# Sixteen matmuls of zeros around the turn of x, and the second half of unit 0's key projection placed later

## What was changed

TensorE's list gets two matmuls of zeros ahead of the turn of unit 0's x and fourteen behind it; each multiplies a 128x128 by a 128x256 float16 view of `x_inv`, which GpSimd has just set to zero, and writes `ps_o`, which nothing reads before the first selection overwrites it. `x_k.0.1` moves from its place ahead of `x_sel_q.0` to a place behind `x_sel_k.1`, and ScalarE's copy of that half moves ahead of `x_copy_sel.4`.

```diff
     pe="""
-    x_turn.0 x_k.0.0 x_q.0 x_k.0.1 x_sel_q.0 x_sel_k.0 x_sel_k.1 x_sel_q.1 x_sel_k.2 x_sel_k.3 x_sel_q.2
+    zero_warm.2 x_turn.0 zero_warm.14 x_k.0.0 x_q.0 x_sel_q.0 x_sel_k.0 x_sel_k.1 x_k.0.1 x_sel_q.1 x_sel_k.2 x_sel_k.3 x_sel_q.2
...
     act="""
     x_rstd.0 x_norm.0 x_rstd.1 x_copy_turned.0 x_norm.1 x_copy_k.0.0 x_spread_q.0 x_split_ctx.1 x_copy_sel.0
-    x_copy_sel.2 x_copy_sel.4 x_copy_k.0.1 x_exp.0.0 x_copy_sel.6 x_exp.0.1 x_copy_sel.8 x_copy_v.0.0
+    x_copy_sel.2 x_copy_k.0.1 x_copy_sel.4 x_exp.0.0 x_copy_sel.6 x_exp.0.1 x_copy_sel.8 x_copy_v.0.0
...
+            def zero_warm(times):
+                pe.wait_ge(sem["consts_set"], 3)
+                for _ in range(times):
+                    mm(ps_o[:, 0:2 * P], x_inv[:].bitcast(F16)[:, 0:P], x_inv[:].bitcast(F16), start=True, stop=True)
```

More of the change, by code:

```diff
@@ L1021, in f_y @@
                 last.then_inc(sem["y_done"], 1)
-            steps = dict(null_turn=null_turn, null_project=null_project, x_k=x_k,
+            steps = dict(zero_warm=zero_warm, null_turn=null_turn, null_project=null_project, x_k=x_k,
                          x_sel_q=x_sel_q, x_sel_k=x_sel_k,
```

## The program it belongs to

```python
# x: (64, 64, 256), ctx: (64, 256, 256); three layers, each added to x
def xattn(src=ctx, dst=layernorm(x)):          # 16 heads of 16
    q = dst @ Wq.T; k = src @ Wk.T; v = src @ Wv.T
    scores = q k^T (per head) + bias[rel_pos]; masked with -1e9
    return softmax(scores) @ v @ Wo.T
x = x + xattn(ctx, layernorm(x))
x = x + attn(layernorm(x))     # 16 heads of 64, l2-normed q and k, 2 null keys, causal
x = x + moe_ffn(layernorm(x))  # 8 experts with low-rank parts, top 2
```

## Baseline

| | before |
|---|---|
| time, median of 3 | 221.93 us (221.48 to 222.14) |
| time of the profiled execution | 224.33 us |
| its span, core 0, the slowest | 222.5 us |
| spans of the other cores | 217.1 to 220.0 us |
| TensorE busy | 194.0 us (87%) |
| VectorE busy | 154.4 us (69%) |
| ScalarE busy | 147.5 us (66%) |
| GpSimd busy | 59.6 us (27%) |

### Profiler output for the unedited kernel

The page is one execution under the profiler, slowest core; times in us unless marked ns, Lnnn a source line. Parts: engine busy times, 40 slices in busy tenths (PEclk is TensorE's granted clock), DMA queues, the critical chain, the costliest instruction groups (busy, mean ns, idle before and its releaser), DMA issues.

```text
span 222.5 us, 5605 instructions; the slowest of 8 cores (217.1 to 222.5 us)
## 1 busy us (share of the span) xinstructions
PE 194.0 (87%) x2181; PEld 141.8 (64%) x2181; DVE 154.4 (69%) x432; ACT 147.5 (66%) x399; POOL 59.6 (27%) x70
## 2 busy tenths in 40 slices
PE   0299979899897999699999999999999967998694
PEld 0146554555475867345998986668677746886593
DVE  1067653978979995999998655998948789224621
ACT  4078999898898999698775789975754333323120
POOL 8128931969506245960001000000010000100000
PEclk9999999999999999999999999999999995899969
DMA  6899991378176806021610000000000000000000
GB/s 101 237 222 301 363 325 51 97 160 268 51 142 209 270 8 210 1 80 41 190 49 3 4 1 24 3 0 3 3 0 3 25 0 4 3 0 0 27 0 24
DMA packets 10106, 19.48 MB, mean 88 GB/s; under 512 B 992, under 2 KB 6624, under 8 KB 9440
## 3 DMA queue, kind: packets, MB, share of 16 engines
q1 hardware_dynamic: 10080, 19.13, 30.1%
HBM read 16.24 MB, written 2.88 MB: 86 GB/s over the span
## 4 chain that ended last, share of the span: by engine, by line
PE 60%; DVE 20%; ACT 7%; POOL 4%; DMA 4%; issue 3%; SPq 1%; DVEq 0%
PE ps_a L916 6%; PE ps_f L1020 5%; PE ps_t L718 5%; DMA ctxT<-in_ctxT 3%; PE ps_f L549 3%; PE ps_f L551 2%; PE ps_f L550 2%; PE ps_s L702 2%; PE ps_p L587 2%; PE ps_p L549 2%; POOL a_wv L1731 2%; PE ps_p L551 2%; PE ps_p L550 2%; PE ps_o L738 2%; PE ps_a L859 2%
## 5 line engine op out<-in xcount | busy, mean ns | idle before, releaser
L1177 ACT ACTIVATE S<-S,x_nmx 128x256 f32<-128x256 f32 x64 | 31.9, 503 | 1.0 <-DVE x_nmx L1440 1.0
L1440 DVE CUSTOM_DVE_ANT_0 S<-ps_s,bias 128x256 f32<-128x256 f32 x64 | 24.7, 421 | 7.6 <-PE ps_s L702 5.4
L1751 POOL TENSOR_TENSOR aN<-aS,a_sum 128x128 f32<-128x128 f32 x4 | 3.8, 938 | 93.1 <-DVE a_sum L1553 93.1
L718 PE MATMUL ps_t<-ident,S 128*128 128x128 f32 x128 | 19.9, 278 | 2.0 <-ACT pT L1193 1.7
L1193 ACT ACTIVATE pT<-ps_t 128x512 f32<-128x512 f32 x32 | 18.9, 589 | 2.2 <-PE ps_t L718 2.1
L718 PEld LDWEIGHTS ps_t<-ident,S 128*128 128x128 f32 x128 | 14.3, 140 | 5.9 <-issue 2.5
L916 PE MATMUL ps_a<-a_wo,aoT 128*128 128x256 f32 x64 | 14.6, 381 | 0.0
L702 PE MATMUL ps_s<-kst,qst 128*128 128x256 f16 x64 | 12.3, 273 | 1.2 <-DVE x_nmx L1440 0.9
L916 PEld LDWEIGHTS ps_a<-a_wo,aoT 128*128 128x128 f32 x64 | 11.9, 190 | 1.8 <-DVE aoT L1564 0.2
L1177 ACT ACTIVATION_READ_ACCUMULATOR S<-S,x_nmx 128x1 f32 x64 | 12.4, 193 | 0.0
L1020 PE MATMUL ps_f<-f_wo,f_h 128*128 128x256 f32 x48 | 10.9, 379 | 0.0
(11 more groups left out here) (355 smaller groups left out, 604.1 us busy)
## 6 DMA issues: line engine op xcount, KB each, us to landing
ctxT<-in_ctxT SPq DMA_DIRECT2D x4, 512.0 KB, 7.7
k_hbm<-kT SPq DMA_DIRECT2D x3, 512.0 KB, 3.8
kst<-k_hbm SPq DMA_DIRECT2D x3, 512.0 KB, 4.1
bias<-in_table SPq DMA_DIRECT2D x8, 128.0 KB, 6.3
a_work<-in_a_wq SPq DMA_DIRECT2D x1, 1024.0 KB, 8.9
f_wo<-in_a_wk SPq DMA_DIRECT2D x1, 1024.0 KB, 11.8
f_wi<-in_a_wv SPq DMA_DIRECT2D x1, 1024.0 KB, 15.3
a_wo<-in_a_wo SPq DMA_DIRECT2D x1, 1024.0 KB, 17.7
```

The costliest lines, as they stand in the source:

```text
L718: last = turn(ps_t[:, (t % 2 * 2 + c) * P:(t % 2 * 2 + c + 1) * P], S[:, t % S_BUFS, c * P:(c + 1) * P], ident[:])
L1177: go(S[:, t % S_BUFS, :], S[:, t % S_BUFS, :], ACT.Exp, bias=x_nmx[:, t:t + 1], scale=-1.0, accum_out=x_sum[:, t:t + 1]).then_inc(sem["exp ...
L1440: nc.vector.tensor_tensor_reduce(out=S[:, t % S_BUFS, :], in0=ps_s[:, t % 2 * TK:(t % 2 + 1) * TK], in1=bias[:, pair, :], scale=-1.0, scal ...
```

## Timing with the edit

Slower: a run takes 1.5% more time than it did.

The change made the kernel slower. The median of six runs is 226.39 us beside 222.06 us before, and the ratio is 1.015, 95% interval 1.0105 to 1.0194. Repeated on another chip it is 225.36 us beside 222.9 us, ratio 1.0063 (1.0012 to 1.0114). The mean over all cores' spans, which hangs less on the slowest core, goes from 218.4 us to 220.7 us there, 2.3 us. The medians count every execution, the ratios only those in which the two dies ran alike and no core fell to a granted clock near 0.81, and the means of spans leave out the executions with such a fall (of the changed kernel 1 of 6 and, on the other chip, 1 of 10; before 0 of 6 and 2 of 19).

A forecast was written before the change was run, and what follows sets the result against it. Core 0 was taken as bound by a chain of waits, not TensorE's throughput; 0.7 us won on core 0 and 1.4 us on core 7 nearly cancel against the exposed projection, giving 221.8 us, range 220.7 to 222.7.

The forecast's parts named there:

- That the zeros bring the first half of the keys to full rate: Start of core 0: this part of the key projection, 3.46 us at half rate, ends 1.6 us sooner, near 12.3.
- That the zeros end just before the context lands: Ahead of the keys: fourteen zeros at half rate last about 3 us and end near 10, just before the context.
- The first selection 0.7 us sooner on one core and 1.4 us on another: First selection: core 0 from 16.62 to about 15.9, 0.7 us won; core 7, at 17.22, about 1.4 us won.
- The chain behind the query projection: Core 0: query projection starts 0.6 us sooner, its hi and lo copies follow, then the first selection.
- The move costs 1.2 us, since half a microsecond of slot waits hides some of it: Behind the selections: second half of the keys exposed, 1.73 us less about 0.5 us of slot waits on core 0.
- That the two nearly cancel, and that ScalarE hands either shift on: First scores: 0.5 us later on core 0, 0.2 sooner on core 7; ScalarE, nearly full until 42, passes it on.
- That the other side would be faster, because a slow core has the whole warm-up won: Slowest core like core 7, more of the exposed projection hidden in slot waits: 220.8 us; chance of faster 0.33.

## Review

### Why the prediction was wrong

The prediction was 221.8 us, no measurable change, with 220.7 to 222.7 us as its range; the kernel took 226.39 us beside 222.06 us (ratio 1.015, 1.0105 to 1.0194). What failed is the sum: 0.7 us won on one core and 1.4 us on another were set against a cost of 1.2 us. The runs show at most a few tenths won and 1.7 us lost.

The main cause is the new place of the second half of unit 0's key projection. Before, it ran while TensorE had to wait for the split queries anyway, which takes 1.84 us from the end of the query projection to the first selection. Behind the third selection it stands in the way of the others, of ScalarE's copies and of the first scores. With this move alone, without any zeros, the kernel took 225.55 us beside 222.9 us (ratio 1.0128), and the mean of the cores' spans rose by 2.8 us; with the zeros alone it did not rise measurably on cores at a full or nearly full clock (218.84 us beside 218.37 us), though other cores fell to a lower clock in every execution and the kernel took 239.64 us. With half of that projection left out, the first scores came 0.86 us sooner after the first selection and the mean span fell by 0.6 to 0.8 us.

Not all of the loss is accounted for. In the moved order without zeros the stretch from the first selection to the first scores grew by 2.3 us in the mean of the cores: 1.7 us on every core, and 1.6 us more on three whose moved projection ran at a granted clock of 0.50. That is 2.3 of the 2.8 us. In the changed kernel, profiled again, it is 1.9 of 2.3 us. With the idle time ahead of the first selection filled with zeros it is 1.7 of 2.7 us. Where the other 0.4 to 1.0 us arise is not shown.

**That the zeros bring the first half of the keys to full rate.** Right in part. It took 3.67 us in the mean of the cores before and 2.41 us after, 1.88 us at best and 3.09 us at worst. The granted clock reads 1.00 in both cases at the start of the kernel, so there only the durations show it; in the moved projection of the slow cores it does read 0.50. The Trainium skill, TensorE: Matmul & The Clock Gate, part 1 on the clock gate, says that the array's clock is 1.2 GHz after idle time and 2.4 GHz under sustained work; the 3.46 us and 1.88 us for the same four records on one core agree with that.

**That the zeros end just before the context lands.** This step failed. It was read from the two cores whose context landed last, at 10.4 and 10.3 us. Six of the eight cores had it at 7.7 to 9.0 us. There the fourteen zeros, 3.2 us from the turn on, held back the projection that they were to speed up. Its start moved from 8.85 to 10.12 us in the mean, 1.27 us, and its duration shrank by 1.26 us, so that it ended when it had ended before. Where the identity matrix lands late, as at 7.77 us on one core, the zeros shift everything behind them.

**The first selection 0.7 us sooner on one core and 1.4 us on another.** It was 0.5 us sooner in the mean of the cores (15.86 to 15.34 us), and the zeros cannot be credited with it: in two kernels with the moved order and no zeros ahead of the keys it came just as early, at 15.38 and 15.34 us. With the zeros and the order of before it came at 15.15 us. Between single executions the landing of x and of the context moves it by as much. What the zeros did shorten is the query projection, from 1.61 to 1.08 us in the mean. The chain behind the query projection was read rightly: on every core of the changed kernel the first selection waits 1.84 us for the split queries.

**The move costs 1.2 us, since half a microsecond of slot waits hides some of it.** This is the term of the sum that was sized too small. From the first selection to the first scores it went from 1.98 to 3.69 us, 1.71 us. Only 0.33 us of slot waits vanished between the fourth selection and the scores, and the detour itself cost 2.05 us on core 0 (from the third selection to the fourth 2.27 us instead of 0.22 us), more than the 1.73 us at which the projection was priced; its four records took 1.98 us there.

**That the two nearly cancel, and that ScalarE hands either shift on.** The balance was wrong: in the two profiled executions the first scores came 1.2 us later. ScalarE was indeed busy 23.0 of the 24 us from 18 to 42 us, and it handed the shift on nearly unchanged (1.0 to 1.2 us) up to 70 us. That the two executions also end 1.2 us apart is in part luck. From 94 to 182 us the changed kernel is 2.0 us behind, and 0.8 us of that comes back at the end, where the granted clock from 182 to 200 us is 0.88 in the mean of the cores before and 0.92 after. The profiled execution before was 1.0 us above its kernel's average in the mean span. One place in the middle at which executions part is a VectorE instruction near 90 us that took 0.74 to 2.30 us before the change, depending on where GpSimd stood, 1.50 us in the mean of the cores, and 1.93 us after. In the moved order without zeros it took 1.06 us, so the longer time does not follow from the move alone.

**That the other side would be faster, because a slow core has the whole warm-up won.** The slowest core of the changed kernel's profile was one on which little was won: its identity matrix came late and its keys still took 3.09 us.

### What to carry to other kernels

Work that runs while an engine waits for something else is free where it is; before moving it, ask what will run in that wait instead. Here nothing did, and 1.7 us of TensorE's work became part of the chain. A fixed number of warm-up matmuls has to end before the earliest core's data lands, not the latest's, and reading two cores of eight is not enough for that. A shorter operation that starts later by the same amount is worth nothing. One profiled execution of each kernel cannot show a gain of 0.5 us at the start, as transfers land at other times in each; a third kernel that shares the stretch, here the one without zeros, shows how much of a difference is chance.

### What was unexpected in the hardware

- With fourteen zeros behind the turn and the order of before, all six executions fell to a granted clock of 0.81 on two to six cores and took 239.64 us. In the profiled one the fall came at 15 to 16 us. In all six the cores fell in pairs (0 and 1, 2 and 3, 4 and 5, 6 and 7). With the same zeros and the moved order, on the same chip, 1 of 10 executions fell, as without any zeros (1 of 10 in the moved order, 2 of 19 before). What the two differ in there is the 1.84 us in which TensorE idles ahead of the first selection, while the second half of the keys filled it in the order of before. That this idle time protects the clock is a guess: the run with fewer zeros was on a chip on which no kernel fell, and one core that had been busy without a break kept its clock.
- The Trainium skill, TensorE: Matmul & The Clock Gate, part 1, describes a current limiter that takes a whole die to 13/16 of the clock once a third core on it runs dense matmuls. The 0.81 agrees with the 13/16. That it takes the die as a whole does not agree: in the profiled execution cores 0 and 1 fell and cores 2 and 3, on the same die, kept 0.977 and 0.990.
- TensorE fell to half rate on some cores close behind a short idle time. In the moved order without zeros three of eight cores took 3.1 to 3.5 us for a projection that takes 2.0 us on the others, behind 1.84 us of idle time and three small selections; the granted clock there goes from 1.00 to 0.50 while the projection runs, on one of them at 17 us. In the changed kernel's second profile one core did, in its first profile none, with half of the projection left out one. That makes 5 of 32 cores; with the idle time filled with zeros it is none of 8, which is too few to show that the filling prevents it.
- One VectorE instruction took three times as long beside a GpSimd one. Before the change, on core 0, it started 0.10 us behind a GpSimd instruction of 2.12 us and took 2.30 us; on core 1 it started 1.67 us behind and took 0.74 us. The lines are core 0, VectorE and GpSimd, then core 1:

```profile
90.82 2.30 DVE L1404 TENSOR_TENSOR anT<-a_nT,anT 128x256 f16<-128x256 f32 x1
90.72 2.12 POOL L1736 TENSOR_TENSOR ctxS<-ctxT,ctxS 128x1024 f16<-128x1024 f32 x1
...
89.81 0.74 DVE L1404 TENSOR_TENSOR anT<-a_nT,anT 128x256 f16<-128x256 f32 x1
88.14 2.13 POOL L1736 TENSOR_TENSOR ctxS<-ctxT,ctxS 128x1024 f16<-128x1024 f32 x1
```
